# Attention over image rows: output product between the gate and value projections, reciprocal sums in the odd transposes' bank ahead of the value products

## The edit

TensorE: the sums (transposes of the spread reciprocals) go ahead of the value products and write `pt_ps[1][:, 0, :]`, so they wait for the copy of head 3, and the next write of that bank, head 1, waits for the gate product that reads them (`g1_ready`). The gate and value projections are taken apart, with the output product between them. VectorE: the gate product with the sums moves between the reductions of heads 1 and 2, the one with the values stays behind head 2; the copy of the values goes ahead of the copy of head 1 and no longer waits for the tanh. ScalarE: the tanh waits for that copy (`v_ready`); the next projections of queries and keys wait for the tanh.

```diff
-        pj_ps, or_ps = pb("at_pj", [P, 2, N]), pb("at_or", [P, 2, N])
+        pj_ps, or_ps = pb("at_pj", [P, 2, N]), pb("at_or", [P, 1, N])
@@ TensorE
                 if u >= 1:
-                    pe.wait_ge(v_ready, r)
+                    pe.wait_ge(g_ready, r)
...
-            def project_gv(r, u):
+            def project_g(r, u):
+                pe.wait_ge(qk_ready, r + 1)
+                nc.tensor.matmul(pj_ps[:, 0, :], b["wg"][:, :], znt[u % 2][:, :], start=True, stop=True)
+
+            def project_v(r, u):
+
                 s = u % 2
-                pe.wait_ge(qk_ready, r + 1)
-                nc.tensor.matmul(pj_ps[:, 0, :], b["wg"][:, :], znt[s][:, :], start=True, stop=True)
                 for t in range(WT):
...
                         pe.wait_ge(pt_odd, r * 2 + h // 2)
+                    if h == 1:
+                        pe.wait_ge(g1_ready, r)
...
                 pe.wait_ge(rb_ready, r + 1)
+                pe.wait_ge(pt_odd, r * 2 + 2)
                 for j in range(WT):
-                    last = nc.tensor.transpose(or_ps[:, 1, j * P:(j + 1) * P],
+                    last = nc.tensor.transpose(pt_ps[1][:, 0, j * P:(j + 1) * P],
...
                 if u >= 1:
+                    sums(i - 1, u - 1)
                     values(i - 1, u - 1)
-                    sums(i - 1, u - 1)
                 if here:
                     transposes(i, u, 0)
                 if before(i, N - AHEAD):
-                    project_gv(i + AHEAD, u + AHEAD)
+                    project_g(i + AHEAD, u + AHEAD)
+                if u >= 1:
+                    output(i - 1, u - 1)
+                if before(i, N - AHEAD):
+                    project_v(i + AHEAD, u + AHEAD)
                 if here:
                     transposes(i, u, 1)
-                if u >= 1:
-                    output(i - 1, u - 1)
@@ VectorE
                 dve.wait_ge(gv_done, r + 1)
-                dve.wait_ge(g_ready, r + 1)
...
-            def gate(r, u):
+            def gate_sums(r, u):
 
                 dve.wait_ge(r_done, r + 1)
                 dve.wait_ge(g_ready, r + 1)
-                dve.scalar_tensor_tensor(g1[:, :], gt[u % GVS][:, :], 1.0, or_ps[:, 1, :], ALU.add, ALU.mult)\
+                dve.scalar_tensor_tensor(g1[:, :], gt[u % GVS][:, :], 1.0, pt_ps[1][:, 0, :], ALU.add, ALU.mult)\
                     .then_inc(g1_ready, 1)
+
+            def gate_values(r, u):
                 dve.wait_ge(g1_ready, r + 1)
...
                     bias_max(i, u, 1)
+                if u >= 1:
+                    gate_sums(i - 1, u - 1)
+                if here:
                     bias_max(i, u, 2)
                 if u >= 1:
-                    gate(i - 1, u - 1)
+                    gate_values(i - 1, u - 1)
...
                     residual(i - 1, u - 1)
+                if before(i, N - AHEAD):
+                    value(i + AHEAD, u + AHEAD)
                 if here:
                     copy_pt(i, u, 1)
-                if before(i, N - AHEAD):
-                    value(i + AHEAD, u + AHEAD)
@@ ScalarE
             def gate(r, u):
-                act.wait_ge(gv_done, r + 1)
+                act.wait_ge(v_ready, r + 1)
```

More of the change, by code:

```diff
@@ L697, in _ @@
                 project_qk(r, r)
-                project_gv(r, r)
+                project_g(r, r)
+                project_v(r, r)
             scores(0, 0)
```

## The computation

```python
x = x + _L0(_gn(x), ...)         # x: (1, 256, 256, 128)
# _L0:
zn = _layer_norm(z, ln_gamma, ln_beta)
q, k, v, g = (proj(Wq), proj(Wk), proj(Wv), proj(Wg))   # zn @ W, (B, N, N, 4, 32)
scores = jnp.einsum('bijhc,bikhc->bihjk', q, k) / np.sqrt(C) + bias[:, None]
attn = jax.nn.softmax(scores, axis=-1)
o = jnp.einsum('bihjk,bikhc->bijhc', attn, v)
o = jax.nn.sigmoid(g) * o
return o.reshape(B, N, N, N_HEAD * C) @ Wout
x = x + _L1(_gn(x), ...)
```

## Baseline

| | |
|---|---|
| time, median of 3 runs | 3743.26 us (3741.26 to 3749.74) |
| the profiled execution, its time | 3749.25 us |
| its span | 3747.4 us, mean granted clock 0.948 |
| PE busy, of the span | 2958.4 us (79%) |
| DVE busy | 2568.4 us (69%) |
| ACT busy | 2211.7 us (59%) |
| POOL busy | 1845.7 us (49%) |
| 1200 to 1600 us (attention): PE, DVE, ACT, POOL busy | 392.70, 335.39, 353.84, 200.62 us |
| granted clock there | 1.00 |
| L776 residual (DVE), idle before it in the whole span | 202.7 us, 202.4 of it for the output product L692 |
| L761 gate times sums (DVE), 1200 to 1800 us | 89 times, 37.5 us busy, 22.4 us idle before |

### Profiler output for the unedited kernel

One profiled execution on the slowest core, in us unless ns is written; L12 is line 12 of the kernel. 1 busy time (PEld: TensorE's weight loads), 2 busy tenths in 40 slices (PEclk: granted clock), 3 DMA queues, 4 the chain that ended last, 5 costly groups with the idle time before them and its releaser, 6 DMA issues. The chain is left out here.

```text
span 3747.4 us, 98846 instructions
## 1 busy us (share of the span) xinstructions
PE 2958.4 (79%) x28695; PEld 2540.6 (68%) x28695; DVE 2568.4 (69%) x8195; ACT 2211.7 (59%) x5951; POOL 1845.7 (49%) x1899
## 2 busy tenths in 40 slices
PE   0176667999999999999999999307999898935565
PEld 0166666777777777777777777206999898934555
DVE  6899996888888888888888888485555454511222
ACT  0133333888888888888888888303555455522222
POOL 0377774445555555444444445226667565303444
PEclk9999999999999999999999999758999899968899
DMA  7444442333333333333333333328475848366654
GB/s 286 149 148 144 143 138 85 72 78 78 78 78 77 78 78 78 78 78 78 78 78 78 78 78 78 102 55 149 126 186 128 157 132 165 89 228 248 249 190 187
DMA packets 660340, 457.26 MB, mean 122 GB/s; under 512 B 312231, under 2 KB 591034, under 8 KB 652843
## 3 DMA queue, kind: packets, MB, share of 16 engines
q1 hardware_dynamic: 644062, 354.44, 37.2%
q10 hardware_dynamic: 16128, 100.67, 7.0%
HBM read 271.28 MB, written 170.15 MB: 118 GB/s over the span
## 5 line engine op out<-in xcount | busy, mean ns | idle before, releaser
L826 ACT ACTIVATE at_p<-at_p,at_top 128x256 f32<-128x256 f32 x2048 | 1016.3, 500 | 13.6 <-DVE at_top L740 3.1
L1173 PE MATMUL cv_cp<-cv_tk,cv_xc 128*128 128x96 f16 (+1 forms) x4608 | 691.4, 259 | 98.6 <-DMA cv_xl<-cv_xc 70.7
L740 DVE CUSTOM_DVE_ANT_0 at_p<-at_s,nbias 128x256 f32<-128x256 f32 x2048 | 759.7, 418 | 1.6 <-PE at_s L648 1.2
L1173 PE MATMUL cv_cp<-cv_tk,cv_xl 128*128 128x36 f16 (+1 forms) x4608 | 622.5, 220 | 9.7 <-issue 9.7
L1173 PEld LDWEIGHTS cv_cp<-cv_tk,cv_xc 128*128 128x128 f16 x4608 | 549.3, 157 | 105.2 <-issue 104.1
L662 PE MATMUL at_ptp<-ident,at_p 128*128 128x128 f32 x4096 | 587.2, 276 | 2.3 <-ACT at_p L826 2.3
L866 POOL TENSOR_TENSOR at_rb<-at_rec,half 128x256 f32<-128x256 f32 x256 | 158.0, 617 | 861.9 <-DVE at_rec L755 861.9
L1173 PEld LDWEIGHTS cv_cp<-cv_tk,cv_xl 128*128 128x128 f16 x4608 | 564.8, 154 | 9.3 <-issue 6.3
L662 PEld LDWEIGHTS at_ptp<-ident,at_p 128*128 128x128 f32 x4096 | 458.7, 141 | 88.5 <-issue 84.2
L834 ACT ACTIVATE at_pt<-at_ptp 128x512 f32<-128x512 f32 x512 | 305.8, 597 | 187.6 <-PE at_ptp L662 152.4
L1149 POOL TENSOR_TENSOR cv_raw<-cv_raw,mean 128x1024 f32<-128x1024 f32 x80 | 240.6, 3007 | 345.6 <-DMA cv_raw<-x_halo 345.6
(11 more groups left out here) (148 smaller groups left out, 6197.1 us busy)
## 6 DMA issues: line engine op xcount, KB each, us to landing
cv_raw<-x_halo SPq DMA_DIRECT2D x80, 512.0 KB, 7.1
st_x<-in_x_dram SPq DMA_DIRECT2D x8, 4096.0 KB, 12.1
no_x<-in_x_dram SPq DMA_DIRECT2D x512, 64.0 KB
zn_transposed<-no_z ACTq DMA_DIRECT2D x64, 512.0 KB, 3.2
at_znt<-zn_transposed SPq DMA_DIRECT2D x256, 128.0 KB, 2.2
at_x<-in_x_dram SPq DMA_DIRECT2D x512, 64.0 KB
x_rows<-at_x SPq DMA_DIRECT2D x512, 64.0 KB
x_halo<-at_x SPq DMA_DIRECT2D x512, 64.0 KB
```

The lines of the kernel that those rows point to most:

```text
L740: last = dve.tensor_tensor_reduce(out=probs[u % 2][:, h, j, :], in0=s_ps[h][:, j, :], in1=b["nbias"][:, j, h, :], scale=1.0, scalar=3.0e38 ...
L826: last = act.activation(row, row, ACT.Exp, scale=-1.0, bias=top[u % 2][:, j, h:h + 1], accum_out=tot[u % 2][:, j, h:h + 1])
L1173: last = nc.tensor.matmul(to, blocks, taps, start=last is None, stop=(high == 1 and arow == 2 and side == 1))
```

## A guess before measuring

TensorE was taken to set the attention loop's pace; a new cycle through output and tanh gave a 6.63 us row, 0.05 to 0.09 us less, times 256 about 13 us: 3730 us, between 3695 and 3766.

## Timing with the edit

Slower: a run takes 0.94% more time than it did.

The changed kernel takes 3781.38 us (median of 4 runs, 3776.83 to 3785.62) against 3746.36 us for the kernel before (4 runs). The ratio is 1.0094, 95% interval 1.0075 to 1.0114: slower by 35 us, where 3730 us was forecast, with 3766 us as the upper end.

What follows compares the result with a forecast made beforehand.

Steps and rivals of the forecast that it cites:

- a new cycle through the output product and the tanh: Attention loop: tanh waits for the value copy, which waits for the residual; next sums at about 9.55, a row of 6.63 us.
- the wait that was to pay for it: TensorE's wait for VectorE's copy of the last transposes, 0.12 us per row; 0.05 to 0.15 us of it was to go.
- what TensorE pays for the sums' place: TensorE's change to 32-column tiles no longer hides in the wait: 0.05 us per row, taken off the gain.
- that same copy: VectorE's copy of the last transposes; the reciprocal sums write into its bank and wait for it, so most of the wait stays.
- the 13 us: Total gain in the attention loop: a row 0.05 to 0.09 us below today's, times 256 rows.
- the smaller of the two differences named: The row of the attention loop was put 0.05 to 0.09 us below today's; the smaller is 0.05 us.
- its way to lose: Output product waits for the second gate product, behind two pairs of bias reductions: +0.1 us per row, 3768 us; slower 0.28.
- VectorE's 0.8 us of waiting for the output product: VectorE's wait per row in the attention loop, held off the path unless it delays the copy of the last transposes.
- the place that the prediction named: TensorE's one visible wait, in front of the value products, for VectorE's copy of the last transposes: 10.7 us in 89 rows.

## Looking back

### Why the prediction was wrong

**What failed.** The prediction made the loop's row 6.63 us, set by a new cycle through the output product and the tanh, and took for granted that without that cycle TensorE's row would be shorter than before. The row measures 6.86 us, against 6.72 before, and both steps failed. With the tanh back in its old order the row is still 6.81 us (3771.08 us), so some 24 of the 35 us have nothing to do with the tanh's wait. The main cause of the loss is the place of the reciprocal sums: ahead of the value products TensorE needs 0.146 us more per row for the same groups, and of the wait that was to pay for it only 0.061 us go (0.718 to 0.657 us), because the sums then wait for GpSimd. The tanh's chain adds the other 10 to 13 us.

**What the change did, in times.** Putting the reciprocal sums ahead of the value products, alone, makes the kernel 66 us slower (3812.80 against 3746.58 us). Adding the early output product, with the tanh as before, gives 42 us of that back (3771.08 us). Letting the tanh wait for the value copy as well takes another 10 us (3781.38 us). The order of these steps matters: the early output product with the sums in their old place is also a loss, 63 us (3814.77 against 3751.87 us), and putting the sums ahead gives much of that back. So the times alone don't share the loss out between the two moves; that the sums' place is what remains is read from TensorE's rows.

**First: what TensorE pays for the sums' place was sized too low.** The prediction put it at 0.05 us per row. The value products use 32-column tiles, the groups around them the full width. In the kernel before, the way into these tiles lay in the wait for the copy, and the sums took the place right behind them. Now the way in lies between sums and values, and the transposes of head 0 follow the values. TensorE's stretch from there to the gate projection is 0.146 us longer (1.860 instead of 1.714 us), and it is so within 0.006 us in every kernel that has the sums ahead. From the last sum to the first value product 0.20 us pass, where 0.11 us pass from one full-width transpose to the next: 0.09 us. The transposes of head 0 take 0.055 us more (0.492 instead of 0.437 us), as they now follow the value products directly; the sums, which did so before, gain nothing, as they now start behind a wait (0.165 us between the two of them in both places). The Trainium skill, page "TensorEngine Tiling (Array Packing)", section "Key Properties", says that "Changing tiling mode (not just tile) drains the TensorE". The trace agrees in so far as each change costs time: the same 0.20 us pass in the changed kernel from the last transpose of head 1 to the first of the scores, which use tiles of 32 rows.

**Second: the wait for GpSimd, which the prediction didn't see.** It said that the sums "now wait for that same copy", the one of head 3, and left out that they also need the reciprocals spread over the channels. The spread starts 0.28 us after the reciprocal's start in most rows and takes 0.62 us; the sums follow about 1.03 us after the reciprocal's start. With the sums ahead in the old kernel and a constant transposed in place of the spread, which leaves the division by the row sums out, they start after 0.84 us; the row fell from 6.98 to 6.78 us, and the kernel was 6 us above the one before (3757.68 against 3751.87 us) instead of 66. In the old order the spread is the larger part of the sums' price. In the changed kernel it decides in a third of the rows only (29 of 87), as long as the tanh's chain holds the copy back.

**Third: the chain through the tanh was found, and its length was wrong.** Output product, residual, value copy, tanh, last exponentials, transposes, copy, sums: the prediction made it a row of 6.63 us and thus just under today's. It measures 6.91 us in the row shown above; a third of the rows take 6.80 us, the others 6.83 to 6.92. Counted from the start of the sums, the output ended at 2.91 us (forecast 2.83), the residual at 3.61 (3.28), the value copy at 3.94 (3.63), the tanh at 4.44 (4.08), the last exponentials at 5.42 (5.08). Most of this is one hand-over: VectorE starts the residual 0.28 us after the output's end at 1508.49, where the prediction's 0.45 us from there to the end of a residual of 0.42 us left 0.03. The row of the old trace that it was read from was one of the 29 in 89 with 0.04 us; the other 60 had 0.29 us and were in the same trace. The start of the sums, 0.06 instead of 0.15 us behind the copy, gave some back. The result is a stretch with the transposes of head 3 that is 0.159 us longer per row. Taken alone, in the kernel before, the same chain costs 233 us (3979.69 us, a single run), so the mechanism is not in doubt.

**Why removing that chain helps so little.** With the tanh moved behind the last exponentials the 0.159 us are gone, but the row falls by 0.05 us only (3768.81 us). The copy is then earlier, and the wait for the spread comes out in every row: the sums start 0.20 us behind the copy instead of 0.09 us in the mean. The remaining cycle is scores, bias, reciprocal, spread, sums. Its links are tight in all rows between 1200 and 1800 us: 0.22 us from the end of the scores to the bias, 0.69 from there to the reciprocal, and 1.02 to 1.11 from there to the sums.

**The prediction's sums.** A row of 6.63 us is 0.09 us below 6.72, which times 256 is 23 us; the 13 us go by the smaller of the two differences named. In its way to lose, 0.15 us more on 6.63 us is 0.06 us above 6.72, not 0.1.

**What was right.** VectorE's 0.8 us of waiting for the output product were rightly taken as mostly worthless: halved (71.5 to 38.6 us in the stretch), it turned into 48.3 us of waiting for the scores. TensorE's wait at the place that the prediction named shrank by 0.173 us per row, more than the 0.05 to 0.15 forecast, but not for its reason alone: with the tanh's chain removed it shrank by 0.061 us, so the rest was merely waited out earlier, in front of the transposes of head 3. The feared way to lose, an output product that waits for the second gate product, did not happen in the changed kernel (0.434 us from gate projection to output, no gap). It does happen when the sums are put back behind the value products: 0.26 us per row, 3814.77 us. So each of the two moves alone is a loss of over 60 us, and both together are still a loss.

**What stays open.** How much the changed kernel would gain if the spread came earlier wasn't tried on it; the constant tile was run on the old order alone. An estimate from the rows: with the tanh in the old order the sums start 0.20 us behind the copy, and without the spread they could start after 0.055; that would be 0.145 us per row, a row of 6.67 us, if nothing else held it. The 42 us of the output product include VectorE's new order (the gate product with the sums one reduction earlier, the value copy ahead of that of head 1), which wasn't taken apart.

### What to carry to other kernels

Before an operation is moved ahead, list every input that it waits for and the time at which each one arrives, not just the one that the trace named last: a producer that had a microsecond of slack (here GpSimd's spread) can become the new limit, and the profile may still put the wait down to the old one. A change of tile on TensorE can hide in a wait, so the order of groups around a wait is part of the price. A wait that shrinks is a gain only if the row shrinks with it. And a hand-over should be read from many rows, with its spread, as a row that recurs 256 times may have two of them.

### What the runs showed of the hardware

- The hand-over from the output product to VectorE's residual has two values, 0.04 us and 0.29 us, and nothing between, in all eight kernels that were profiled. The pattern repeats every six rows, the length of the loop's body: short in 29 of 89 rows in the kernel before, in 29 of 88 in the changed one. In the kernel before the rows are 6.61 us with the short and 6.78 us with the long one, a difference of 0.17 us, more than the change itself moved. The trace shows what goes with it. The residual waits for several semaphores, the output's named first. In the 29 short rows line 774 needs no register operation, these waits were passed before the output's end, and the residual itself waits for the output. Whether the loss goes when the output's wait is put last wasn't tried.
- From the end of VectorE's copy of head 3, the sums (full-width transposes) start after 0.055 us and the value products (32-column tiles) after 0.146 us, in every row of the kernels where nothing else holds them. That the tile is the reason isn't shown: the value products have the copy's semaphore on an instruction of its own ahead of their first weight load, the sums wait for it with that load.
- From one full-width transpose to the next 0.109 us pass, and 0.20 us from the last one to the first product in 32-column or 32-row tiles. The first transpose behind the value products or the scores, or behind a wait, holds the second back by some 0.055 us (0.14 to 0.17 instead of 0.109 us).

The view of line 774 in the kernel before, 1200 to 1800 us, which the first point rests on (kind and count; the shortest, median and longest in ns; the first and last start in us):

```profile
L774 DVEq ALU_OP  x60: 40/40/40, 1203.9 to 1795.7; - x60
L774 DVEq EVENT_SEMAPHORE  x29: 21/21/21, 1222.9 to 1787.8; - x29
```
